# A fused Mamba and attention block on one core: the Mamba phase of the next element runs beside the attention phase of this one, by one static interleaving of their steps on every engine

## The chip, the cores and the metric

The kernel runs on 1 core of one Trainium2 chip. The metric is the device time in microseconds (us) of one execution, which handles a batch of 16 elements. A core has five engines that run their own instruction lists in order: PE (matrix multiply, with its weight loads shown as PEld), DVE (vector), ACT (activation functions), POOL (a second, slower vector engine) and SP, which here only issues DMA transfers. They meet through semaphores: an instruction waits until a counter has reached a value, and whatever stands behind it on its engine waits too.

## What is computed

For each of 16 elements a sequence of 1152 tokens (128 of text, 1024 of an image) with 128 features runs through two phases. The second needs the result of the first, and no element needs another.

```python
h = tok(x) @ W + pe; h = concat([h, txt])          # 1152 x 128
# phase 1, "Mamba": two layers on layernorm(h)
for l in range(2):
    xin, z = split(m @ Wi[l])                       # 256 channels each
    xs = silu(causal_conv4(xin) + cb)
    dt, B, C = split(xs @ Wx[l])                    # B, C: 16 states
    delta = softplus(dt @ Wdt[l] + bdt)
    s[t] = exp(delta[t] * A) * s[t-1] + delta[t] * xs[t] * B[t]   # 256 x 16 states, over t
    y = (sum over the 16 states of s[t] * C[t]) + xs * D
    m = layernorm(y * silu(z) @ Wo[l] + m) * g + b
h = h + m
# phase 2, "attention": on x = layernorm(h)
# a router picks 1 of 4 experts for a spatial and for a temporal (causal) attention,
# a cross attention (queries spatial, keys and values temporal) follows, then an MLP;
# each of the three attentions has 8 heads of 16, with a softmax over 1152 keys
h = h + ffn(x)
```

## The kernel before

Everything is written out by hand with semaphores. Each engine has one loop over the 16 elements (`Fori(0, B)`), and its body holds the whole of an element: first Mamba, then attention. Features or channels lie on the 128 partitions, tokens along the free dimension.

**Mamba.** After the set-up of a layer (convolution, projections, softplus) come 32 steps: 16 states times two halves of 576 tokens, for both channel groups at once. A step is: PE spreads a row of B over the partitions (L486) and a row of C (L492); DVE multiplies B in (`drives`, L838); ACT makes the decay exp(delta*A) (L682) and copies C from PSUM (L687); DVE runs the recurrence as two scans of 576 columns (L865); POOL multiplies the state by C (L1032); PE adds that to y in PSUM by a product with the identity (L476).

**Attention.** It is done for three attentions in turn (`a` = 0 spatial, 1 temporal, 2 cross), each in four pairs of heads. Queries and keys are split into three bf16 parts that go to DRAM and come back stacked (L347, L353). Each pair needs two passes over the scores. The first finds the largest score of each query: PE makes a block of scores (`max`, L554) and DVE reduces it (L960; for the first pair ACT and a scan, L715 and L957, help). The second makes the scores again (`exp`, L586), with the maximum already subtracted inside the product; ACT takes the exponential (L737), and PE multiplies by the values (`weigh`, L604). `ORDER` lists these steps, with the first pass of the next pair beside the second pass of this one.

PSUM has 8 banks of 128 x 512 f32. A block of the first pass is one bank of 384 columns and rotates over three banks (seven for the first pair, `MAX_BANK`); the second pass rotates over two places of two banks, in the last pair over three (`SCORE_BANKS`). So PE fills one place while DVE or ACT reads another:

```python
MAX_BANK = [(5, 6, 7, 0, 1, 2, 3)[i % 7] if pair == 0 else 5 + i % 3
SCORE_BANKS = [(2 * (i % 2) if pair < PAIRS - 1 or i < 2 else (0, 2, 5)[i % 3])
```

Attention ends with the division by the softmax sums (L612, L620, L1006), the output projections, a layer norm and the MLP.

Of the kernel before, what the change touches and what calls it, by code (L numbers as in the profile page):

```python
# [20 lines left out]
TH = T // 2  # L30
TQ = TH // 2
EPS = 1e-5
SMALL_E = 2.0 ** -10
LAG = 3
OUTS = 4
# [4 lines left out]
ATT = 3  # L40
AW = 6 * P + 3


_F32 = [
    ("tok_w", D), ("pe", IMG), ("wi", L * 512), ("conv_b", L * U),
    ("wx", L * U * SR), ("wdt", L * 256), ("bdt", L * U), ("a_log", L * U * NS), ("d_skip", L * U),
    ("wo", L * U * D), ("ln_g", L), ("ln_b", L), ("r_w1", D), ("r_b1", 1), ("r_w2", 2 * EXP),
    ("r_b2", 2 * EXP), ("norms", 6), ("expert", EXP * 2 * AW), ("cross", AW), ("m_w1", 4 * D),
    ("m_b1", 4), ("m_w2", 4 * D), ("m_b2", 1), ("mean_mat", P), ("identf", P), ("sum_row", 4),
    ("masks", 2), ("eps", 1), ("conv_w", L * TAPS * 256),  # L50
# [3 lines left out]
for _name, _w in _F32:  # L54
# [1074 lines left out]
```

## Time and profile before

| | |
|---|---|
| time, median of 3 runs | 21229.03 us (21226.74 to 21245.93) |
| span of the profiled execution | 21216.4 us |
| PE busy, share of the span | 14863.9 us, 70% |
| DVE | 12641.2 us, 60% |
| ACT | 7701.9 us, 36% |
| POOL | 2716.4 us, 13% |

The span runs from the first to the last instruction of the profiled execution; its own time outside the span is not shown, and the median of the runs lies 12.6 us above the span. Busy time is a mean over stages with different limits: no engine is busy all the time, and which one holds a stage up is read from that stage.

### The profile page before, as it was taken

How to read it: one execution, taken by the hardware profiler on the slowest of the kernel's cores; microseconds unless marked ns; L12 is line 12 of the kernel's file. 1: busy time of each engine (PE TensorE's matmuls, PEld its weight loads, DVE VectorE, ACT ScalarE, POOL GpSimd, SP SyncE). 2: the span in 40 equal slices, each digit the busy share in tenths (PEclk: the TensorE clock that was granted, in tenths of full speed). 3: DMA queues.
4: the chain of work that ended last, by engine and by line, in shares of the span. 5: the costliest groups of instructions: out<-in, count | busy, mean ns of one | idle time of the engine just before them, and what ended most of it. 6: DMA issues, size and time to landing. Idle time of an engine off the chain costs nothing. (4 is left out here: it accounts for less than half of the span.)

```text
span 21216.4 us, 219693 instructions
## 1 busy us (share of the span) xinstructions
PE 14863.9 (70%) x68704; PEld 7313.5 (34%) x68800; DVE 12641.2 (60%) x17596; ACT 7701.9 (36%) x10354; POOL 2716.4 (13%) x1028
## 2 busy tenths in 40 slices
PE   5776767767677676776767767677676776767767
PEld 3333333333333333333333333333333333333333
DVE  7556474664746647466474664746647466474664
ACT  3333433334333343333433334333343333433333
POOL 2011020110201102011030110301103011030110
PEclk8887878878788787887878878788787888878888
DMA  0100101001010010100101001010010100101001
GB/s 19 21 12 11 22 2 21 12 11 21 2 21 12 11 21 2 21 12 11 21 2 21 12 11 21 2 21 12 11 21 2 21 12 11 21 2 25 8 11 22
DMA packets 133492, 294.89 MB, mean 14 GB/s; under 512 B 15603, under 2 KB 17651, under 8 KB 131907
## 3 DMA queue, kind: packets, MB, share of 16 engines
q1 hardware_dynamic: 132342, 280.37, 7.5%
q8 instruction: 622, 10.19, 0.2%
q14 instruction: 528, 4.33, 0.1%
HBM read 183.23 MB, written 94.43 MB: 13 GB/s over the span
## 5 line engine op out<-in xcount | busy, mean ns | idle before, releaser
L1032 POOL TENSOR_TENSOR arena<-arena 128x1152 f32<-128x1152 f32 x1024 | 2716.2, 2653 | 17698.2 <-DVE arena L865 17698.2
L960 DVE TENSOR_REDUCE arena<-PS 128x1 f32<-128x384 f32 (+2 forms) x7872 | 3686.9, 527 | 1567.0 <-PE PS L554 892.3
L476 PE MATMUL PS<-arena,W 128*128 128x288 f32 x8192 | 2972.2, 520 | 809.2 <-POOL arena L1032 492.3
L737 ACT ACTIVATE arena<-PS 128x768 f32<-128x768 f32 (+2 forms) x3456 | 2629.3, 781 | 2076.2 <-PE PS L586 1718.2
L554 PE MATMUL PS<-arena 96*128 96x384 bf16 (+2 forms) x9216 | 2744.4, 362 | 698.0 <-DMA arena<-parts_dram 299.0
L682 ACT ACTIVATE arena<-arena,a_neg 128x576 f32<-128x576 f32 x2048 | 1475.6, 767 | 3388.1 <-DVE arena L865 3191.6
L476 PEld LDWEIGHTS PS<-arena,W 128*128 128x128 f32 x8192 | 1901.8, 244 | 1713.7 <-POOL arena L1032 837.7
L604 PE MATMUL PS<-arena 128*32 128x384 f32 (+2 forms) x13824 | 2192.7, 490 | 89.6 <-DVE arena L998 66.5
L586 PE MATMUL PS<-arena 99*128 99x384 bf16 (+2 forms) x9216 | 2161.8, 325 | 0.0
L554 PEld LDWEIGHTS PS<-arena 96*128 96x128 bf16 x9216 | 907.0, 101 | 2328.1 <-DVE arena L960 1226.1
L486 PE MATMUL PS<-arena,CB 96*128 96x288 bf16 x2048 | 469.1, 314 | 1729.9 <-DVE cen L838 579.7
L998 DVE TENSOR_TENSOR arena<-PS,rstd 64x384 f32<-64x384 f32 x512 | 281.7, 550 | 1933.9 <-ACT rstd L729 1932.4
L417 PE MATMUL PS<-CB 128*128 128x512 bf16 x2016 | 609.7, 473 | 1094.0 <-DMA arena<-parts_dram 1078.1
L865 DVE TENSOR_TENSOR_SCAN arena<-arena,sq 128x576 f32<-128x576 f32 x704 | 1375.1, 1992 | 0.0
L865 DVE TENSOR_TENSOR_SCAN arena<-arena,rstd 128x576 f32<-128x576 f32 x672 | 1335.1, 2025 | 0.0
L865 DVE TENSOR_TENSOR_SCAN arena<-arena,cen 128x576 f32<-128x576 f32 x672 | 1321.0, 2004 | 0.0
L586 PEld LDWEIGHTS PS<-arena 99*128 99x128 bf16 x9216 | 715.9, 98 | 1673.1 <-ACT arena L737 619.8
L410 PE MATMUL PS<-arena,W 128*128 128x384 f32 (+2 forms) x2304 | 941.2, 569 | 292.5 <-DVE arena L852 96.8
L737 ACT ACTIVATE rstd<-PS 128x768 f32<-128x768 f32 (+2 forms) x1152 | 903.7, 784 | 464.5 <-PE PS L586 453.6
L604 PE MATMUL PS<-rstd,arena 128*32 128x384 f32 (+2 forms) x4608 | 962.5, 497 | 26.8 <-DVE arena L998 26.8
L486 PEld LDWEIGHTS PS<-arena,CB 96*128 96x128 bf16 x2048 | 127.5, 100 | 2236.7 <-DVE sq L838 736.4
L957 DVE TENSOR_TENSOR_SCAN cen<-PS,cen 128x384 f32<-128x384 f32 x336 | 317.9, 946 | 856.6 <-PE PS L554 433.4
(162 smaller groups left out, 15278.6 us busy)
## 6 DMA issues: line engine op xcount, KB each, us to landing
arena<-parts_dram SPq DMA_DIRECT2D x576, 288.0 KB, 9.6
parts_dram<-arena SPq DMA_DIRECT2D x288, 288.0 KB, 8.6
arena<-arena SPq DMA_DIRECT2D x576, 4.5 KB
outT<-result_sb SPq DMA_DIRECT2D x16, 576.0 KB, 3.3
W<-params SPq DMA_DIRECT2D x1, 6039.0 KB
arena<-consts SPq DMA_DIRECT2D x1, 2240.0 KB
arena<-xT SPq DMA_DIRECT2D x16, 116.0 KB
arena<-params SPq DMA_DIRECT2D x1, 1024.0 KB
```

What stands on the lines that cost most here:

```text
L410: x = mm(PS[0:rows, 3 * n + c, 0:C3], lhsT, rhs[:, c * C3:(c + 1) * C3], start=(i == 0), stop=(i == len(pairs) - 1))
L417: mm(PS[:, 4, :], ident, CB[:, 3 * P:3 * P + 512], start=True, stop=True)
L476: x = mm(PS[:, 2 * u + q, 0:TQ], identf, outs[:, r % OUTS, u, q * TQ:(q + 1) * TQ], start=(n == 0), stop=(n == NS - 1))
L486: x = mm(PS[:, 4 + q, 0:TQ], pick[:, n, :], bc_parts[0:96, t0 + q * TQ:t0 + (q + 1) * TQ], start=True, stop=True)
L554: x = mm(dst, q_stack[0:KQ, h, qb * P:(qb + 1) * P], k_stack[0:KQ, h, c * C3:c * C3 + cols], start=True, stop=not diag)
L586: x = mm(PS[:, bank, s:C3], k_stack[0:KQ + 3, h, kb * P:(kb + 1) * P], q_stack[0:KQ + 3, h, qc * C3 + s:(qc + 1) * C3], start=True, stop=n ...
L604: x = mm(PS[o:o + 32, 4, s:C3], v_aug[:, kb, 2 * pair + j, :], wts[n % 4][:, j, s:C3], start=(kb < sets), stop=(kb >= keys - sets))
L682: A(decay[:, r % 2, u, :], delta[:, u, t0:t0 + TH], ACT.Exp, scale=a_neg[:, col:col + 1]).then_inc(S["decay_ready"], 1)
L737: A(wts[n % 4][:, :, s:C3], PS[:, SCORE_BANKS[n]:SCORE_BANKS[n] + 2, s:C3], ACT.Exp).then_inc(S["weights"], 1)
L865: nc.vector.tensor_tensor_scan(state[:, r % 3, u, :], decay[:, r % 2, u, :], drive[r % 3][:, u, :], init, ALU.mult, ALU.add).then_inc(S["s ...
L960: nc.vector.tensor_reduce(max3[:, pair, qb, j, c:c + 1], PS[:, MAX_BANK[m], 0:cols], AX.X, ALU.max).then_inc(S["max_read"], 1)
L1032: nc.gpsimd.tensor_tensor(outs[:, r % OUTS, :, :], state[:, r % 3, :, :], cc, ALU.mult).then_inc(S["out_ready"], 1)
```

## The change

The kernel is rewritten so that the steps of the two phases are two lists, `M_ORDER` (Mamba) and `A_ORDER` (attention). `merged` makes one list of them: it always takes the next step from the list of which the smaller share of its total weight is done. Every engine walks the same merged list and does its part of each step. The Mamba phase of element 0 runs alone first, the loop runs 15 times over attention of element b beside Mamba of element b+1, and the attention of element 15 runs alone at the end.

For both phases to have their buffers at once, memory is divided anew. In PSUM, Mamba has banks 0 to 2; attention has one place of two banks for all its helper products, the first pass among them (`AUX0`), one place of two banks for the scores of the second pass (`SCORE0`) and one bank for the weighted values. Attention works in quads of four heads (`q` = 0 to 5: temporal, spatial, cross, two each); a step of the first pass fills the two banks with blocks of two heads, and one DVE instruction reduces both.

The Mamba steps change too: 48 steps a layer of 384 tokens in place of 32 of 576; C comes by DMA from DRAM, spread over the partitions, in place of PE and ACT; POOL multiplies in place and saves the last state for the next piece (DVE did that); y is summed by four products of 64 x 64 tiles.

```diff
+AUX0, SCORE0, VALUE = 3, 5, 7
-MAX_BANK = [(5, 6, 7, 0, 1, 2, 3)[i % 7] if pair == 0 else 5 + i % 3
-            for a in range(ATT) for pair in range(PAIRS) for i in range(len(max_units(a == 1)))]
+def weight(step):
+    what = step[0]
+    if what == "scan":
+        return 2.1
+    if what == "drive":
+        return 1.0
+    if what == "top":
+        return 0.95 if TURN[step[1] // 2] != TEMPORAL else 0.7
...
+    if what == "exp":
+        return 0.9
+    return 1.9
+def merged(first, second):
+    total = [sum(weight(s) for s in o) for o in (first, second)]
+    done, at, order = [0.0, 0.0], [0, 0], []
+    while at[0] < len(first) or at[1] < len(second):
+        i = 0 if at[1] >= len(second) or (at[0] < len(first) and done[0] / total[0] <= done[1] / total[1]) else 1
+        step = (first, second)[i][at[i]]
+        order.append(("AM"[i], step))
+        done[i] += weight(step)
+        at[i] += 1
+    return order
+HEAD = A_ORDER.index(("lcopy", 3, 1)) + 1
+PROLOGUE = [("M", s) for s in M_ORDER]
+BODY = [("A", s) for s in A_ORDER[:HEAD]] + merged(A_ORDER[HEAD:], M_ORDER)
+EPILOGUE = [("A", s) for s in A_ORDER]
...
+            program(PROLOGUE, None, (None, 0))
+            with pe.Fori(0, B - 1) as b:
+                program(BODY, (b, 0), (b, 1))
+            program(EPILOGUE, (None, B - 1), None)
...
+                    elif what == "max":
...
+                        pe.wait_ge(S["aux_read"], at(ea, "aux_read", AUX[step]))
...
+                        for j in range(2):
+                            dst = PS[:, AUX0 + j, 0:cols]
...
+                    elif what == "exp":
...
+                        pe.wait_ge(S["weights"], at(ea, "weights", n))
...
+                    elif what == "top":
...
+                        dve.wait_ge(S["aux_full"], aux_filled(ea, ("max", q, i)))
+                        reduce(max3[:, qb, 2 * p:2 * p + 2, c], PS[:, AUX0:AUX0 + 2, 0:cols], AX.X, ALU.max).then_inc(S["aux_read"], 1)
...
+                    for i in range(2):
+                        for j in range(2):
+                            rows, cols = slice(64 * i, 64 * i + 64), slice(64 * j, 64 * j + 64)
+                            x = mm(PS[cols, i, 0:C3].rearrange("p (u t) -> p u t", u=U), identf[rows, rows],
+                                   state[rows, r % RING, :, j * HC:(j + 1) * HC], start=(n == 0), stop=(n == NS - 1))
```

What stands on DVE in the middle of Mamba's steps, before: a drive (`TENSOR_TENSOR`, B times the input, read from PSUM) and two scans (printed as `SCALAR_TENSOR_TENSOR`), and nothing else.

```order
L838 TENSOR_TENSOR cen<-arena,PS 128x1152 [waits state_ready,b_bcast]
L859 REGISTER_ALU
L865 SCALAR_TENSOR_TENSOR arena<-arena,rstd 128x576 [waits out_ready,input_ready,decay_ready]
L865 SCALAR_TENSOR_TENSOR arena<-arena,rstd 128x576
L834 REGISTER_ALU
```

DVE goes from the scans straight to the next drive. The same engine in the change, in the second layer's steps beside the first pass of a cross quad: `L1114` is a block of the first pass (two banks of scores of two heads, read from PSUM; it waits for PE's `aux_full`), `L1022` the drive, `L1033` the scans.

```order
L1114 TENSOR_REDUCE max<-PS 128x2 [waits aux_full]
L1113 REGISTER_ALU
L1114 TENSOR_REDUCE max<-PS 128x2 [waits aux_full]
L1019 REGISTER_ALU
L1022 TENSOR_TENSOR ring<-dx,PS 128x768 [waits y_sum,b_bcast]
L1113 REGISTER_ALU
L1114 TENSOR_REDUCE max<-PS 128x2 [waits aux_full]
L1113 REGISTER_ALU
L1114 TENSOR_REDUCE max<-PS 128x2 [waits aux_full]
L1033 SCALAR_TENSOR_TENSOR ring<-ring 128x384 [waits input_ready,decay_ready]
L1033 SCALAR_TENSOR_TENSOR ring<-ring 128x384
L1113 REGISTER_ALU
```

Between two Mamba instructions of DVE now stand reduces of the attention, here two to four; some of them follow directly on another reduce.

On PE, in the first and second pass of an attention, before: `L554` fills one bank of the first pass, `L604` weighs values, `L586` makes the scores of a unit of the second pass.

```order
L554 MATMUL PS<-arena 128x384 [waits max_read]
L596 REGISTER_ALU
L604 MATMUL PS<-arena 32x384 [waits weights]
L604 MATMUL PS<-arena 32x384
L586 MATMUL PS<-arena 128x384 [waits weights]
L586 MATMUL PS<-arena 128x384
L550 REGISTER_ALU
```

PE in the change, in the first pass of a cross quad: `L685` fills both banks of the one helper place and waits until DVE has read them (`aux_read`); `L604` (a new line of that number) spreads B, and `L527` sums y in 64 x 64 tiles.

```order
L685 MATMUL PS<-k_stack,big 128x384 [waits aux_read]
L685 MATMUL PS<-k_stack,big 128x384
L597 REGISTER_ALU
L604 MATMUL PS<-bc_parts,CB 128x384 [waits out_ready,input_ready]
L527 MATMUL PS<-ring,W 64x384 x4
L680 REGISTER_ALU
```

Both lists held a wait for the reader; before, `max_read` was for the block three or more earlier, now `aux_read` is for the block just before. Between two fills stands Mamba's work of a step, where the merged list has a step there.

PE in the change where quad 3 (the second spatial one) or 5 is in its second pass: `L711` makes the scores of a unit into the one score place, `L729` weighs the values of a pair of units.

```order
L711 MATMUL PS<-big,k_stack 128x384 [waits weights]
L711 MATMUL PS<-big,k_stack 128x384
L729 MATMUL PS<-big,v_aug 32x384 [waits weights]
L729 MATMUL PS<-big,v_aug 32x384 x3
L706 REGISTER_ALU
```

Each `L711` waits for the exponential just before it (`weights`), where it waited for the second or third before it.

## Rows read from the trace of the kernel before

**Rows 1.** The profile's page: busy us by engine, share of the span, instructions.

```profile
PE 14863.9 (70%) x68704; PEld 7313.5 (34%) x68800; DVE 12641.2 (60%) x17596; ACT 7701.9 (36%) x10354; POOL 2716.4 (13%) x1028
```

**Rows 2.** Single lines of DVE, with first and last start: element begins, Mamba ends, element ends.

```profile
L789 DVE COPY h<-arena x16: 226/227/228, 50.9 to 19893.9; 128x128 f32<-128x128 f32 x16
...
L881 DVE TENSOR_TENSOR h<-h,h_pad x16: 1359/1359/1360, 603.1 to 20444.7; 128x1152 f32<-128x1152 f32 x16
...
L1019 DVE SCALAR_TENSOR_TENSOR result_sb<-PS,W,h x16: 1417/1418/1419, 1363.1 to 21211.7; 128x1152 f32<-128x1152 f32 x16
```

**Rows 3.** Windows of one element: Mamba, head of attention, attention, MLP; busy us by engine.

```profile
core 0: us, PE busy (x) PEld busy (x) DVE busy (x) ACT busy (x) POOL busy (x), PEclk, DMA share, GB/s
...
5330.00:5880.00 550.00, 349.39 (x1084) 199.91 (x1083) 416.25 (x308) 182.59 (x241) 169.76 (x64) 0.79 0.00 0
5880.00:5970.00 90.00, 40.12 (x147) 27.91 (x146) 32.50 (x56) 11.45 (x12) 0.00 (x0) 0.65 0.37 60
5970.00:6600.00 630.00, 499.15 (x2898) 198.59 (x2903) 327.02 (x718) 277.19 (x385) 0.00 (x0) 0.87 0.11 18
6600.00:6655.00 55.00, 42.06 (x160) 30.87 (x160) 11.91 (x15) 10.16 (x9) 0.00 (x0) 0.75 0.01 4
```

**Rows 4.** Timeline of DVE and POOL in Mamba's steps: start, duration, instruction.

```profile
5411.99 2.60 DVE L865 TENSOR_TENSOR_SCAN arena<-arena,sq 128x576 f32<-128x576 f32 x2
...
5467.73 1.35 DVE L838 TENSOR_TENSOR sq<-arena,PS 128x1152 f32<-128x1152 f32 x1
5469.00 3.84 DVE L865 TENSOR_TENSOR_SCAN arena<-arena,cen 128x576 f32<-128x576 f32 x2
...
5467.74 2.63 POOL L1032 TENSOR_TENSOR arena<-arena 128x1152 f32<-128x1152 f32 x1 [2.68 <-DVE arena L865]
```

**Rows 5.** Groups by line and shape: count, busy us, mean ns of one.

```profile
L960 DVE TENSOR_REDUCE arena<-PS 128x1 f32<-128x384 f32 x7104 | 3494.6, 546 | 900.9 <-PE PS L554 892.3 <-PE PS L557 3.8
L737 ACT ACTIVATE arena<-PS 128x768 f32<-128x768 f32 x3168 | 2495.4, 808 | 1909.2 <-PE PS L586 1718.2 <-PE PS L589 177.4
L838 DVE TENSOR_TENSOR sq<-arena,PS 128x1152 f32<-128x1152 f32 x352 | 471.7, 1340 | 19.8 <-PE PS L486 12.1 <-issue 5.6
L957 DVE TENSOR_TENSOR_SCAN cen<-PS,cen 128x384 f32<-128x384 f32 x336 | 317.9, 946 | 856.6 <-PE PS L554 433.4 <-ACT cen L715 422.4
L960 DVE TENSOR_REDUCE arena<-PS 128x1 f32<-128x128 f32 x384 | 107.8, 281 | 656.1 <-PE PS L557 656.1
L869 DVE COPY arena<-arena 128x2 f32<-128x2 f32 x512 | 86.7, 169 | 17.6
```

**Rows 6.** Timeline at handovers: DVE to PE, PE to DVE, two 384-column score products.

```profile
5420.12 1.35 DVE L838 TENSOR_TENSOR sq<-arena,PS 128x1152 f32<-128x1152 f32 x1
5421.53 0.42 PE L486 MATMUL PS<-arena,CB 96*128 96x288 bf16 x2 [0.20 <-DVE sq L838]
...
5343.75 4.21 PE L433 MATMUL PS<-W,stats 128*128 128x128 f32 x18 [1.50 <-DVE stats L779]
5347.99 1.35 DVE L782 TENSOR_TENSOR h_pad<-cen,PS 128x1152 f32<-128x1152 f32 x1 [4.30 <-PE PS L433]
...
6517.59 0.82 PE L586 MATMUL PS<-arena 99*128 99x384 bf16 x2
```

**Rows 7.** PE's timeline: value products in four 32-column tiles, next product, y's sums.

```profile
6507.99 0.85 PE L604 MATMUL PS<-arena 128*32 128x384 f32 x8
6508.77 0.50 PE L586 MATMUL PS<-arena 99*128 99x384 bf16 x2
...
5443.88 2.21 PE L476 MATMUL PS<-arena,W 128*128 128x288 f32 x8 [0.42 <-POOL arena L1032]
```

**Rows 8.** Waits (us in total, times, longest), and timeline from a quad's maxima to its scores.

```profile
PE PS L417 <- DMA arena<-parts_dram: 1078.1, 48, 23.5
...
5998.05 1.12 ACT L721 ACTIVATE arena<-PS 6x1152 bf16<-6x1152 f32 x1 [5.79 <-PE PS L563]
...
6003.80 0.49 PE L586 MATMUL PS<-arena 99*128 99x384 bf16 x2
```

More of the change, by code:

```diff
@@ L171, in scores_before @@
-def scores_before(n, first):
-    return next((m for m in range(n - 1, first - 1, -1) if SCORE_BANKS[m] == SCORE_BANKS[n]), None)
-PER["scores"] = PER["weights"] = PER["weights_used"] = sum(N_SCORES)
-PER["max_scores"], PER["max_copied"], PER["max_read"] = sum(N_MAX), COPIES[-1], READS[-1]
-PER["tops_kept"] = GROUPS[-1]
-PER["heads_read"] = ATT * PAIRS * 3
-READ_COPIES = [sum(halves(a == 1, qc) == 2 for a in range(ATT) for pair in range(PAIRS) for qc in range(3)
-                   if (a, pair, qc) < (a1, p1, q1)) for a1 in range(ATT) for p1 in range(PAIRS) for q1 in range(3)]
@@ L182, with mamba_order, norm @@
-PER["heads_copied"] = READ_COPIES[-1] + 1
-PER["max_split"] = PER["max_turned"] = PER["max_rows"] = ATT * PAIRS
-PER["max_rows_in"] = ATT * PAIRS * 3 * 16
-PER["dve_step"] = 123
+KEPT_COLS = F32_AT["wi_x"][0]
+BF_COLS = 3 * P + NS * P
+def mamba_order():
+    order = [("load",), ("emb",), ("emb_add",)]
+    def norm(i):
+        return [("cen", i), ("cen_copy", i), ("var", i), ("dev", i), ("rstd", i), ("spread", i), ("norm", i)]
+    order += norm(0)
+    for l in range(L):
+        if l > 0:
+            order.append(("affine", l))
+        order += [("conv", l, 0), ("silu_x", l, 0), ("conv", l, 1), ("silu_x", l, 1), ("dbc", l), ("dt_rows", l), ("bc_rest", l),
+                  ("bc_mid", l), ("bc_parts", l), ("dt", l, 0), ("abs", l, 0), ("dt", l, 1), ("abs", l, 1),
+                  ("log", l), ("small", l, 0), ("z", l, 0), ("delta", l, 0), ("silu_z", l, 0), ("small", l, 1), ("z", l, 1),
+                  ("delta", l, 1), ("silu_z", l, 1), ("first", l), ("drive", l, 0)]
+        for r in range(STEPS):
+            if r % NS == LAG and r > NS:
+                order.append(("gate", l, r // NS - 1))
+            order.append(("scan", l, r))
+            if r + 1 < STEPS:
+                order.append(("drive", l, r + 1))
+        order += [("sums", l), ("gate", l, CH - 1)] + norm(l + 1)
+    return order + [("affine", L)]
@@ new lines, with first_unit @@
+M_ORDER = mamba_order()
+A_ORDER = attention_order()
+AUX_STEPS = ("lcen", "lvar", "lspread", "r1", "r2", "proj", "v", "max", "turn", "denom", "inv_spread", "join", "fc1", "fc2")
+AUX = {}
+for _s in A_ORDER:
+    if _s[0] in AUX_STEPS:
+        AUX[_s] = len(AUX)
+SLOT_STEPS = ("emb", "cen", "var", "spread", "conv", "z", "dbc", "dt")
+SLOT = {}
+for _s in M_ORDER:
+    if _s[0] in SLOT_STEPS:
+        SLOT[_s] = len(SLOT)
+def first_unit(q):
+    return sum(len(score_units(TURN[p // 2])) for p in range(q))
@@ L1106, in constants @@
 def constants():
[L1108 to L1109 removed]
+    pick = np.zeros((P, NS, P), np.float32)
+    for n in range(NS):
         pick[[n, 32 + n, 64 + n], n, :] = 1.0
```

1647 lines of the change are left out of this document (900 added, 747 removed).

## The prediction

> **What bounds the kernel now.** I read the page first: PE is busy 70% of the span, DVE 60%, and no engine is full [rows 1]. A mean over the span doesn't say why, so I cut one element into stretches. Three DVE lines mark the cuts: an element begins at L789, its Mamba ends at L881, its attention at L1019 [rows 2]. From the last element, Mamba takes 20444.7 - 19893.9 = 551 us and the attention phase 21211.7 - 20444.7 = 767 us; an element comes every (21211.7 - 1363.1)/15 = 1323 us. The windows say what fills them [rows 3]. In Mamba DVE is busy 416 of 550 us and POOL 170; in the 90 us head of the attention phase nobody is; in the 630 us of attention PE is busy 499 and DVE 327. Each phase leaves idle what the other needs. Over the element DVE sums to 788 us and PE to 931 us, of 1323.
>
> The timeline of Mamba's steps shows its limit [rows 4]. Before POOL has work a pair of scans takes 2.60 us; beside POOL it takes 3.84, while the drive, which reads PSUM, keeps its 1.35 us although POOL runs all through it. The scans stand until POOL is done: POOL's product of 2.63 us and its wait of 2.68 for the next pair of scans are the whole step, 5.3 us; 64 of them are 340 of the 551 us.
>
> **The change, part by part.** The time becomes 13 us around the span, 51 us before the first element [rows 2], Mamba alone once, 15 loops, and attention alone once. My sum is made against the span of 21216.4 us; the median lies 13 us above it, and I keep that 13.
>
> *Mamba alone.* The steps become 96 of two scans of 384 columns (0.946 each, as the other scan of that width takes [rows 5]), and POOL's product falls to 2.63 x 768/1152 = 1.75 us. With 0.15 for saving the state on POOL, which no row shows there (DVE's copy takes 0.17 [rows 5]; nothing to 0.3 moves the sum by 2 us a loop at most, as it lies beside attention), a step is 1.89 + 1.75 + 0.15 = 3.8 us: 96 x 3.8 = 365 in place of 340, so 551 + 26 = 577 us.
>
> *DVE's work in a loop.* Counted from the built order, by durations of [rows 5]. First-pass blocks: 288, of which 264 reduce 768 columns, 12 reduce 512 and 12 reduce 256. A reduce costs 281 ns at 128 columns and 546 at 384, so 1.035 ns a column: 0.94, 0.68 and 0.41 us, in sum 261. Scans: 192 x 0.946 = 182. Drives: 96 x 1.340 x 768/1152 = 86. All else (set-up, norms, splits, gates) is some 85 widths of 1152 columns at 1.34 = 114, and 90 narrow ones of 0.17 = 15. The sum is 658 us, against 788: the scans no longer stand behind POOL, since a drive and mostly two or more reduces come between two scans, and POOL's 1.9 us lie beside them.
>
> No row has a reduce beside POOL. Below, it costs nothing, as the drive shows; above, it stands like a scan, 96 x 1.75 = 168 us a loop. I take nothing: the reduce reads PSUM alone, so the drive is its nearest row. The Trainium skill's page "SBUF — State Buffer" (section "Who interferes with whom") says that a DVE instruction with two SBUF inputs and a POOL instruction that reads SBUF lock each other out, and that a reduce never does. By that page the cost is nothing too; by the scans' row taken alone the loop would be 168 us longer.
>
> *Refills.* This is the price of the change. Both passes of attention now have one place each in PSUM, so PE can refill only after the reader is done. After a reduce DVE waits for the handover to PE (0.06: drive ends 5421.47, product starts 5421.53), for two products of 384 columns (0.50 at the full clock [rows 7], 0.82 at half), and for 0.03 back [rows 6]: 0.59 to 0.91 us. At the attention stretch's granted clock of 0.87 [rows 3], a quarter of the time at half, that is 0.67. In the loop's DVE order 167 of the 288 reduces stand directly behind another reduce; the others have a scan or a drive ahead, which covers the refill. 167 x 0.67 = 112 us (99 to 152). Mamba alone has none; attention alone has 282, 189 us.
>
> *Stretches in which DVE has too little.* Here both lists wait for something else.
> - The head: 90 us with 33 of DVE [rows 3], up to 24 of them waiting for the stacks from DRAM [rows 8], before a quad's first scores. Mamba's set-up beside it gives DVE some 10 us more and lengthens it somewhat: 75 us idle.
> - The second passes of quads 3 and 5 have no first pass beside them. A unit costs ACT 0.81 [rows 5] and the same refill, 1.48 us; 54 units are 80 us. Quad 3 shares PE with layer 2's set-up, 42 f32 products, two passes each of 2.21/8 x 384/288 = 0.37 us [rows 7] = 31 us, mostly in the way: 105 us with 25 of DVE. Quad 5 runs beside ten Mamba steps: 88 with 28. Idle: 140.
> - Divisions, joins, the cross queries' way through DRAM: 50.
> - From a quad's maxima to its first scores at quads 0 and 4: 6003.80 - 5998.05 = 5.8 us [rows 8], and the splitting ahead of it 3: 18.
> - The MLP: 55 us with 12 of DVE [rows 3], with Mamba's last norm beside it: 27.
>
> They are 310 us; these are estimates, and I keep 200 to 420. **A loop is 658 + 112 + 310 = 1080 us.**
>
> *Attention alone* has DVE's 326 us of attention work, 189 of refills and the same holes, wider where Mamba filled them: 75, 2 x 78, 50, 18, 43 and some 13 of single waits: 870 us, against 767 before.
>
> *Does PE hold it up instead?* Its 931 us [rows 3] lose y's sums, 64 x 2.21 = 141, and gain 96 x 0.85 = 82, if the 64 x 64 tiles run beside each other as the four 32-column tiles do, eight passes in 0.85 us [rows 7]: 872 of 1080. It is next in line. If the tiles run in turn, a sum costs 2.21 x 384/288 = 2.95, 202 us a loop more, and PE is as long as the loop. I take 0.85, since the row with tiles is the nearer one. ACT's 482 us [rows 3] lose the copies of C and gain little.
>
> *Transfers.* C comes in 96 DMAs a loop from SP's queue, behind waits for the stacks' transfers. The ring holds three steps ahead, 3 x 1080/96 = 34 us, more than the longest wait for such a transfer, 23.5 [rows 8]; hidden, and 10 us a loop if not.
>
> **Sum:** 13 + 51 + 577 + 15 x 1080 + 870 = 17,711 us; I predict 17,710.
>
> **The rivals.** With everything but the loop at 1511 us:
> - *The holes close* (17%): Mamba's steps fill DVE wherever attention leaves it, and the loop is near DVE's work and refills, 770, up to 960; at 900 the time is 15,010 us. For it: the merged list keeps both phases moving all the time. Against it: each engine is in order, so a Mamba step behind a waiting attention step waits too.
> - *The tiles run in turn, or changing between tile shapes costs PE* (15%): the loop follows PE, some 1190, up to 1314: at 1190, 19,360 us. For it: no row has 64 x 64 tiles, and the order changes shapes twice a step. Against it: between 128 x 32 tiles and whole products the timeline has no gap, 6507.99 to 6508.77 for eight passes [rows 7]. The Trainium skill's "TensorEngine Tiling (Array Packing)" (section "Key Properties") says that a change of mode drains the engine, and that tiles run in parallel. No run here shows the first, and it is the rule that speaks against this change.
> - *Slower than before* (7%): the in-order lists make the phases take turns, a late step of one holding the other on all engines, so that the loop is attention alone and Mamba alone in a row, 870 + 577 = 1447: 23,216 us. It decides where the loop passes (21,229 - 1511)/15 = 1314, that is, where less than 133 of Mamba's 577 us are hidden. For it: one place in PSUM leaves no slack. Against it: the two limits differ, a scan is what hides a refill.
> - *No change* (1%): it would need the loop at 1314 by chance.
>
> **How the numbers follow.** My case has 60%: loops from 960 to 1150, 15,900 to 18,760 us. The range that leaves out 2 in 10 cuts into the closed holes below and into PE's case above: 15,000 to 19,900 us. What this kernel's measurement can tell from no change is about 0.2%, 42 us. Faster takes all cases but the last two: 0.92; same 0.01; slower 0.07.
>
> **What would show it.** Right: an element every 1080 us or so; scans near 0.95 us with little standing behind POOL; reduces of about 0.94 with idle time of 0.6 to 0.7 before them, released by PE; exponentials alone every 1.5 us in quads 3 and 5; DVE busy 60% and PE 75 to 80%, POOL 17%. Wrong: y's sums of 2 us and more, reduces of 2 us beside POOL, POOL waiting for C's transfers, or PE waiting for one phase's data while the other phase's is ready.

## The result, and the profile after

The changed kernel takes 20,656.13 us (median of 3 runs, 20,630.37 to 20,680.29): 0.973 of the time before, interval 0.971 to 0.9745. Faster it is, but by 573 us where 3,519 were forecast, and outside the range (15,000 to 19,900 us). The profiled span is 20,628.4 us; in it PE's granted clock falls from a mean of 0.821 to 0.706.

The page of the changed kernel: PE keeps its 70%, though the change leaves it less to do, and DVE falls from 60% to 51% [rows 1]. PEclk is the granted clock in 40 slices, in tenths of 2.4 GHz (5 is the lower level, 1.2 GHz).

```profile
PE 14454.8 (70%) x69864; PEld 5614.0 (27%) x69864; DVE 10615.9 (51%) x12565; ACT 7295.8 (35%) x10076; POOL 3093.1 (15%) x2596
...
PEclk6677776677767777667777677776667776777766
```

An attention phase begins at POOL's sum of h (L1186) and ends at DVE's last result (L1150). Their groups, with first and last start, answer to [rows 2]:

```profile
L1186 POOL TENSOR_TENSOR hA<-h,h_pad x16: 2615/2617/2622, 624.1 to 19572.2; 128x1152 f32<-128x1152 f32 x16
L1150 DVE SCALAR_TENSOR_TENSOR xt<-PS,W,hA x32: 817/818/820, 1877.8 to 20624.4; 128x576 f32<-128x576 f32 x32
```

Mamba alone ends at 624 (forecast 51 + 577 = 628). A loop is (19572.2 - 624.1)/15 = 1263.2 us (forecast 1080), attention alone 20628.4 - 19572.2 = 1056 (forecast 870). The miss is 15 x 183 in the loops and 186 in the attention alone: the same size with Mamba beside it and without.

One loop, cut at the end of each quad's maxima and at the last read of each quad's second pass, in windows (answers to [rows 3]). In order: head (with the start of quad 0's first pass); first pass of quad 0; its second pass with 1's first; 1 with 2; 2 with 3; rest of 2; **second pass of quad 3 alone**; joins; **first pass of quad 4**; 4 with 5; rest of 4; **second pass of quad 5**; MLP.

```profile
core 0: us, PE busy (x) PEld busy (x) DVE busy (x) ACT busy (x) POOL busy (x), PEclk, DMA share, GB/s
9466.50:9571.00 104.50, 68.97 (x241) 42.90 (x240) 39.52 (x59) 36.42 (x37) 0.00 (x0) 0.73 0.30 52
9571.00:9632.60 61.60, 23.96 (x88) 8.91 (x88) 37.80 (x47) 1.13 (x1) 0.00 (x0) 0.53 0.04 13
9632.60:9729.80 97.20, 71.84 (x386) 26.27 (x383) 55.81 (x72) 33.50 (x53) 17.93 (x18) 0.64 0.07 18
9729.80:9904.20 174.40, 130.27 (x686) 44.53 (x683) 123.47 (x140) 61.59 (x101) 45.75 (x44) 0.70 0.19 47
9904.20:10066.10 161.90, 129.10 (x715) 50.05 (x712) 107.47 (x130) 63.73 (x91) 30.89 (x18) 0.80 0.13 28
10066.10:10097.50 31.40, 27.68 (x121) 15.58 (x119) 4.35 (x4) 15.08 (x17) 0.00 (x0) 0.94 0.15 43
10097.50:10229.50 132.00, 94.74 (x394) 26.93 (x394) 24.96 (x23) 65.89 (x77) 0.00 (x0) 0.63 0.04 7
10229.50:10272.00 42.50, 24.95 (x128) 16.13 (x128) 22.45 (x26) 16.40 (x24) 10.94 (x10) 0.83 0.58 108
10272.00:10380.50 108.50, 59.22 (x193) 11.69 (x193) 74.86 (x86) 8.96 (x16) 17.90 (x18) 0.50 0.07 20
10380.50:10503.20 122.70, 96.25 (x587) 29.19 (x586) 96.70 (x114) 61.14 (x90) 31.92 (x32) 0.86 0.10 28
10503.20:10512.80 9.60, 7.19 (x38) 1.79 (x35) 8.53 (x8) 4.14 (x7) 4.53 (x5) 0.50 0.08 24
10512.80:10628.70 115.90, 91.22 (x466) 25.66 (x466) 29.67 (x34) 56.34 (x79) 17.51 (x10) 0.69 0.06 18
10628.70:10729.70 101.00, 70.40 (x322) 47.41 (x323) 29.81 (x45) 31.52 (x41) 16.07 (x8) 0.79 0.15 57
sum 1263.20, PE 895.78 PEld 347.04 DVE 655.39 ACT 455.84 POOL 193.44; mean PE 68.91 PEld 26.70 DVE 50.41 ACT 35.06 POOL 14.88
```

DVE's work is 655 us as forecast (658); what is wrong is the idle time, length less DVE's busy time: 608 in place of 422. The clock column tells of a kernel that before ran its attention at 0.87 [rows 3]: here most of it lies between 0.50 and 0.86.

The windows begin 28 us behind this loop's own sum (9438.1; the next is at 10707.3), so the first row lacks 28 us of the head and the last holds 22 us of the next one. And this is one loop of 15. Over all of them the stretches keep their length within some 3 us (standard deviation), but for quad 5's second pass: 110.3 us on the mean, deviation 4.9, from 101.1 us to the 115.9 shown here. DVE's longest waits in the same loop (us in total, times, longest):

```profile
DVE max L1114 <- PE PS L685: 194.1, 168, 8.3
DVE ring L1022 <- PE PS L604: 73.4, 12, 13.7
DVE heads_o L1139 <- PE PS L746: 59.6, 8, 34.4
DVE inverse L1134 <- PE PS L737: 44.3, 4, 23.6
DVE max L1114 <- PE PS L688: 39.8, 29, 9.3
```

For blocks of the first pass (L685, L688) DVE waits 194.1 + 39.8 = 234 us, 197 times, 1.19 us on the mean; forecast were 167 waits of 0.67. Sorted, in the same trace, by what stands ahead of the reduce on DVE: 167 refills directly behind another reduce, as many as forecast, wait 166 us (0.99 on the mean, 0.92 in the middle); 25 refills behind a scan or a drive wait 36 us, where none was forecast; and 5 waits, 32 us, are for the first block of a quad, which is no refill. The timeline of quad 4's first pass in the attention alone shows one at its barest (answers to [rows 6]):

```profile
20232.58 0.82 PE L685 MATMUL PS<-k_stack,big 96*128 96x384 bf16 x2 [1.05 <-DVE max L1114]
20233.44 0.96 DVE L1114 TENSOR_REDUCE max<-PS 128x2 f32<-128x768 f32 x1 [0.92 <-PE PS L685]
...
20234.46 0.82 PE L685 MATMUL PS<-k_stack,big 96*128 96x384 bf16 x2 [1.05 <-DVE max L1114]
20235.31 0.96 DVE L1114 TENSOR_REDUCE max<-PS 128x2 f32<-128x768 f32 x1 [0.92 <-PE PS L685]
```

PE waits for DVE, DVE for PE, and PE's two products take 0.82 us, the half-clock figure: a unit is 1.87 us.

### The profile page after: what moved, and what is told of

Same layout as the page of the kernel before. It is cut to its first block, busy times and chain, and to the rows that moved or that the text cites. A ratio compares the mean times of both kernels' runs of the same rounds, so it can differ in the third digit from the quotient of the medians.

```text
span 20628.4 us, 213360 instructions
## 1 busy us (share of the span) xinstructions
PE 14454.8 (70%) x69864; PEld 5614.0 (27%) x69864; DVE 10615.9 (51%) x12565; ACT 7295.8 (35%) x10076; POOL 3093.1 (15%) x2596
## 4 chain that ended last, share of the span: by engine, by line
PE 51%; DVE 22%; issue 10%; ACT 8%; DMA 4%; SPq 1%; DVEq 0%; POOL 0%; ACTq 0%; POOLq 0%
DVE max L1114 12%; PE PS L685 12%; PE PS L711 8%; PE PS L729 8%; PE PS L506 6%; PE PS L527 5%; ACT big L894 4%; DVE ring L1033 4%; PE PS L513 3%; DVE ring L1022 2%; DMA big<-parts_dram 2%; PE PS L746 1%; PE PS L531 1%; PE PS L737 1%; PE PS L604 1%
## 5 line engine op out<-in xcount | busy, mean ns | idle before, releaser
L1114 DVE TENSOR_REDUCE max<-PS 128x2 f32<-128x768 f32 (+2 forms) x4608 | 4246.2, 921 | 3864.9 <-PE PS L685 3194.2
L894 ACT ACTIVATE big<-PS 128x768 f32<-128x768 f32 (+2 forms) x4608 | 3609.3, 783 | 7083.2 <-PE PS L711 5769.4
L685 PE MATMUL PS<-k_stack,big 96*128 96x384 bf16 (+2 forms) x9216 | 3088.3, 423 | 3363.6 <-DVE max L1114 2990.6
L711 PE MATMUL PS<-big,k_stack 99*128 99x384 bf16 (+2 forms) x9216 | 2918.0, 403 | 1137.2 <-ACT big L894 952.3
L1182 POOL TENSOR_TENSOR ring<-ring 128x768 f32<-128x768 f32 x1536 | 2775.6, 1807 | 3289.6 <-DVE ring L1033 3201.1
L729 PE MATMUL PS<-big,v_aug 128*32 128x384 f32 (+2 forms) x18432 | 2572.9, 643 | 5.6 <-ACT big L894 2.1
L685 PEld LDWEIGHTS PS<-k_stack,big 96*128 96x128 bf16 x9216 | 643.9, 107 | 6320.9 <-DVE max L1114 5403.2
L788 ACT ACTIVATE ring<-delta,a_neg 128x384 f32<-128x384 f32 x3072 | 1704.4, 605 | 1836.2 <-DVE ring L1033 1820.5
L527 PE MATMUL PS<-ring,W 64*64 64x384 f32 x12288 | 2171.6, 689 | 0.0
L1033 DVE TENSOR_TENSOR_SCAN ring<-ring,last 128x384 f32<-128x384 f32 x2048 | 2065.3, 1050 | 107.8 <-ACT ring L788 65.9
L1022 DVE TENSOR_TENSOR ring<-dx,PS 128x768 f32<-128x768 f32 x1536 | 1449.0, 943 | 1034.6 <-PE PS L604 1010.1
L711 PEld LDWEIGHTS PS<-big,k_stack 99*128 99x128 bf16 x9216 | 840.5, 111 | 3215.5 <-ACT big L894 2260.3
L1033 DVE TENSOR_TENSOR_SCAN ring<-ring 128x384 f32<-128x384 f32 x1024 | 1006.3, 1024 | 27.4 <-DVE ring L1022 6.8
L604 PE MATMUL PS<-bc_parts,CB 96*128 96x384 bf16 x1504 | 648.7, 431 | 296.9 <-DVE ring L1022 275.8
L729 PEld LDWEIGHTS PS<-big,v_aug 128*32 128x32 f32 x18432 | 420.0, 124 | 1142.8 <-issue 991.1
L527 PEld LDWEIGHTS PS<-ring,W 64*64 64x64 f32 x12288 | 464.9, 168 | 564.3 <-issue 557.4
L506 PE MATMUL PS<-h_pad,conv_wi 128*128 128x384 f32 x1536 | 523.5, 497 | 43.1 <-ACT h_pad L806 21.5
```

The source lines that it names most:

```text
L506: x = mm(PS[0:rows, c, 0:C3], lhsT, rhs[:, c * C3:(c + 1) * C3], start=(i == 0), stop=(i == len(pairs) - 1))
L527: x = mm(PS[cols, i, 0:C3].rearrange("p (u t) -> p u t", u=U), identf[rows, rows], state[rows, r % RING, :, j * HC:(j + 1) * HC], start=(n ...
L604: mm(PS[:, 2, 0:C3], pick[:, n, :], bc_parts[0:96, k * C3:(k + 1) * C3], start=True, stop=True).then_inc(S["b_bcast"], 1)
L685: x = mm(dst, q_stack[0:KQ, r, 2 * p + j, qb * P:(qb + 1) * P], k_stack[0:KQ, r, 2 * p + j, c * C3:c * C3 + cols], start=True, stop=not diag)
L711: x = mm(PS[:, SCORE0 + j, s:C3], k_stack[0:KQ + 3, r, h, kb * P:(kb + 1) * P], q_stack[0:KQ + 3, r, h, qc * C3 + s:(qc + 1) * C3], start= ...
L729: x = mm(PS[32 * h:32 * h + 32, VALUE, s:C3], v_aug[:, kb, 4 * (q % 2) + h, :], wts[:, (n + h // 2) % 4, h % 2, s:C3], start=(kb == 0), st ...
```

## The experiments

My theory after reading: the single places cost more than I priced, because they make PE wait in short bursts and the clock goes down with it. The rivals: PE's own list (y's sums, weighs) is the bound; or the two phases disturb each other. All kernels were timed against the kernel before. The loop is the distance of the first and the last sum on POOL, divided by 15, as above; the last column but one is the attention alone.

| kernel | median us | ratio to before | loop | alone | clock |
|---|---|---|---|---|---|
| changed kernel | 20,656 | 0.971 to 0.9745 | 1263 | 1056 | 0.706 |
| e1_warm | 20,293 | 0.954 to 0.9575 | 1244 | 1026 | 0.761 |
| e3_halves | 19,493 | 0.917 to 0.920 | 1196 | 930 | 0.721 |
| e4_apart | 26,421 | 1.243 to 1.249 | 1647 | 1071 | 0.608 |
| e5_no_sums | 21,091 | 0.992 to 0.995 | 1294 | 1061 | 0.629 |
| e6_warm_more | 20,171 | 0.949 to 0.952 | 1236 | 1027 | 0.810 |
| e7_halves_warm | 19,042 | 0.895 to 0.898 | 1171 | 910 | 0.827 |
| e8_both | 18,795 | 0.884 to 0.887 | 1154 | 860 | 0.736 |
| e9_both_warm | 18,686 | 0.879 to 0.882 | 1144 | 842 | 0.834 |
| e10_idle_sums | 21,146 | 0.993 to 0.997 | 1298 | 1067 | 0.707 |
| e11_weigh_late | 20,578 | 0.968 to 0.972 | 1259 | 1060 | 0.710 |
| e12_both_warm_tops | 18,590 | 0.875 to 0.878 | 1144 | 824 | 0.786 |

### e1_warm: extra products while PE would wait

```diff
                         x.then_inc(S["aux_full"], 1)
+                        if q in (0, 4):
+                            for _ in range(12):
+                                mm(PS[:, VALUE, C3:512], ident, ident, start=True, stop=True)
```

> Behind each fill of the first-pass place in quads 0 and 4 (90 units an element, where no second pass runs beside) PE makes 12 extra bf16 products of 128 columns into spare columns of the value bank; nobody reads them. Theory: the single places make PE wait in short bursts, and the granted clock falls to half for it; with the extra products the clock rises there from 0.50, the two products take 0.5 us in place of 0.82, a unit 1.55 us in place of 1.87, so 90 x 0.32 = 29 us an element and some 20,200 us in all. Rival A: the clock is held down by something else than PE's waiting; it stays at 0.50, and the extra 12 x 0.107 = 1.3 us make the unit 2.2 us: some 21,100 us. Rival B: these stretches are covered by the Mamba steps beside them: no change of the time, 20,650 us, though the unit in the last element falls.

Measured 20,293 us, 363 less, for more work. The timeline of the same pass in the attention alone, a few units in:

```profile
19939.30 0.50 PE L685 MATMUL PS<-k_stack,big 96*128 96x384 bf16 x2 [0.38 <-DVE max L1117]
...
19939.63 0.83 PE L692 MATMUL PS<-CB 128*128 128x128 bf16 x12
19939.83 0.96 DVE L1117 TENSOR_REDUCE max<-PS 128x2 f32<-128x768 f32 x1 [0.59 <-PE PS L685]
...
19940.85 0.50 PE L685 MATMUL PS<-k_stack,big 96*128 96x384 bf16 x2 [0.38 <-DVE max L1117]
```

The two products take 0.50 us in place of 0.82, DVE's wait is 0.59 in place of 0.92, the unit 1.55 in place of 1.87, as expected. In a loop, joins and quad 4's first pass together go from 150.4 to 138.0 us, at a clock of 0.59 and then 0.94, and quad 0's first pass from 83.3 to 77.9, at 0.56 and then 0.83 (windows of the changed kernel, then of this one):

```profile
10229.00:10379.40 150.40, 83.36 (x313) 27.08 (x313) 96.23 (x110) 25.83 (x40) 28.84 (x28) 0.59 0.22 45
9548.20:9631.50 83.30, 33.20 (x116) 12.39 (x116) 50.84 (x61) 2.26 (x2) 0.00 (x0) 0.56 0.08 16
```

```profile
10140.10:10278.10 138.00, 97.45 (x961) 67.26 (x961) 95.59 (x110) 25.80 (x40) 28.87 (x28) 0.94 0.24 50
9462.40:9540.30 77.90, 53.04 (x548) 41.87 (x545) 50.83 (x62) 2.26 (x2) 0.00 (x0) 0.83 0.09 18
```

On the mean of the 15 loops the first goes from 150.4 to 138.1 and quad 0's pass from 84.1 to 78.1: 18 of the 19 us that a loop gained, where 29 were expected. Quad 5's second pass got no extra products, and it shows why one loop is not enough to compare. In this kernel's loop it takes 101.2 us at 0.85, and 115.9 at 0.69 in the loop of the changed kernel shown above. But the changed kernel's third loop has 101.1 at 0.85 as well (its window, then this kernel's), and the means of the 15 loops are 110.3 and 108.7:

```profile
4215.30:4316.40 101.10, 75.10 (x466) 21.57 (x466) 30.73 (x36) 55.97 (x78) 18.06 (x10) 0.85 0.08 20
```

```profile
10413.60:10514.80 101.20, 75.11 (x466) 21.62 (x466) 30.79 (x36) 55.99 (x79) 18.07 (x10) 0.85 0.07 20
```

Shown: with products in the place of PE's waiting the clock in these two passes rises, and they are on the path. Rivals A and B fall.

### e3_halves: the first pass in two places

```diff
-            steps += [("max", q, i), ("top", q, i)]
+            for j in range(2):
+                steps += [("max", q, i, j), ("top", q, i, j)]
...
-                        pe.wait_ge(S["aux_read"], at(ea, "aux_read", AUX[step]))
+                        pe.wait_ge(S["aux_read"], at(ea, "aux_read", AUX[step] - (i > 0 or j > 0)))
...
-                        reduce(max3[:, qb, 2 * p:2 * p + 2, c], PS[:, AUX0:AUX0 + 2, 0:cols], AX.X, ALU.max).then_inc(S["aux_read"], 1)
+                        reduce(max3[:, qb, 2 * p + j:2 * p + j + 1, c], PS[:, AUX0 + j, 0:cols], AX.X, ALU.max).then_inc(S["aux_read"], 1)
```

(In the merged list each half of such a reduce weighs 0.55 in place of 0.95 for the whole, or 0.4 in place of 0.7, so that order changes a little too; the attention alone has no merged order.)

> The first pass goes head by head: one product of 384 columns, one reduce of 384, banks 3 and 4 in turn, so that PE refills one bank while DVE reads the other; 576 reduces in place of 288. Theory (the refill of the single place is the miss): in quad 4's first pass alone two heads take 2 x 0.55 + 0.1 = 1.2 us in place of 1.87; over the element 60 to 120 us less, some 19,000 to 19,700 us. Rival A (PE's own order is the bound in the stretches with both passes): only quads 0 and 4 gain, 90 x 0.65 = 58 us, and the other 198 units pay some of the 0.14 us that two narrow reduces cost more than a wide one: 20,000 to 20,300 us. Rival B (DVE's work is the bound): 288 x 0.14 = 40 us an element more, 21,300 us.

Measured 19,493 us: 67 us less a loop, 126 in the attention alone. DVE's waits for blocks of the first pass fall, in one loop, from 234 to 132 us (us in total, times, longest), while DVE's work rises from 655 to 672:

```profile
DVE max L1114 <- PE PS L685: 101.6, 66, 7.0
DVE max L1114 <- PE PS L688: 30.2, 24, 10.7
```

The clock hardly moves (0.721). So the single place of the first pass is the largest part of the miss that one edit gives back, 67 of 183 us a loop, and rivals A and B fall: all stretches with both passes but the last got shorter, not only quads 0 and 4.

### e4_apart: no interleaving

```diff
-BODY = [("A", s) for s in A_ORDER[:HEAD]] + merged(A_ORDER[HEAD:], M_ORDER)
+BODY = [("A", s) for s in A_ORDER[:HEAD]] + [("A", s) for s in A_ORDER[HEAD:]] + [("M", s) for s in M_ORDER]
```

> Only the list of a loop is changed: behind the head come all attention steps, then all Mamba steps of the next element, no interleaving; places in PSUM and instructions as in the changed kernel. Theory (the attention phase itself got longer, by its single places, whether Mamba runs beside it or not): a loop is 1056 + 573 = 1629 us, 26,100 us in all, and the overlap hides 366 us an element. Rival (what Mamba does beside it is what lengthens attention): alone, attention goes back toward the 767 us of before, a loop is some 1340 to 1400 us and the time 22,000 us or so.

Measured 26,421 us, a loop of 1647: the two phases in a row, a little over their sum. Its trace has the sums that open an attention, and the two last results of the first loop:

```profile
L1186 POOL TENSOR_TENSOR hA<-h,h_pad x16: 2613/2616/2622, 621.4 to 25330.0; 128x1152 f32<-128x1152 f32 x16
...
L1150 DVE SCALAR_TENSOR_TENSOR xt<-PS,W,hA x2: 817/817/817, 1662.2 to 1667.3; 128x576 f32<-128x576 f32 x2
```

In its first loop the last result stands at 1667.3 us, 1046 after the sum that opens the attention at 621.4, though no Mamba step runs beside it; Mamba isn't what lengthens it. The interleaving is worth 1647 - 1263 = 384 us an element; the forecast had 870 + 577 - 1080 = 367. Of the 384, 1056 - 767 = 289 go back to the longer attention, and 573 - 551 = 22 to the longer Mamba phase.

### e5_no_sums and e10_idle_sums: less work for PE, and filler in its place

```diff
+                            wide = HC if n in (0, NS - 1) else 1
...
-                                   state[rows, r % RING, :, j * HC:(j + 1) * HC], start=(n == 0), stop=(n == NS - 1))
+                                   state[rows, r % RING, :, j * HC:j * HC + wide], start=(n == 0), stop=(n == NS - 1))
```

> The products that sum y over the states are cut to 2 of 384 columns in 14 of 16 states (y is left incomplete), so 1.41 us of PE a step falls to some 0.2: 84 x 1.2 = 100 us of PE less an element. Theory (refills and score waits at half clock bound the attention, the sums stand in their way only now and then): 20 to 50 us an element, 19,900 to 20,350 us. Rival A (PE is full in the stretches with both passes, and the 64x64 tiles are what lengthened the loop): about the whole 100 us, 19,150 us. Rival B: the sums hide, 20,650 us.

Measured 21,091 us: 435 us *more*, for some 100 us less of PE's work an element. None of the three cases had that. PE's busy time rises from 14,455 to 14,681 us, and the clock falls from 0.706 to 0.629. So the kernel with filler in the place of the sums:

```diff
+                        if 0 < n < NS - 1:
+                            for _ in range(8):
+                                mm(PS[:, i, C3:512], ident, ident, start=False, stop=False)
```

> As the kernel with the y sums cut to 2 columns in 14 of 16 states (21,091 us at a granted clock of 0.629), but in the place of each cut sum PE makes 16 extra bf16 products of 128 columns into spare columns of the two banks, 0.85 us at the full clock, about what a sum takes. Theory (the cut kernel is slower because PE works less and the clock falls): the clock comes back to 0.70 or more and the time to 20,000 to 20,700 us, though PE does more. Rival (the cut sums let the Mamba steps run ahead and collide with attention; the clock is a side effect): the extra products change nothing or cost their PE time, 21,000 to 21,800 us.

Measured 21,146 us at 0.707: the clock came back and the time didn't. My expectation failed, and the time is the rival's. The stretch of quads 2 and 3, in windows of one loop of e5_no_sums and then of e10_idle_sums:

```profile
10140.90:10314.90 174.00, 146.08 (x712) 57.36 (x712) 108.27 (x126) 63.73 (x91) 30.90 (x18) 0.61 0.13 26
```

```profile
10205.60:10368.30 162.70, 132.56 (x968) 69.35 (x968) 107.75 (x126) 63.72 (x91) 30.90 (x18) 0.85 0.13 28
```

Over the 15 loops it takes 162.7 us at 0.80 in the changed kernel, 169.0 at 0.64 without the sums, and 161.6 at 0.86 with filler: there the loss comes and goes with the clock, 6 of the 31 us that a loop lost. The MLP has 78.0 us at 0.83, 87.3 at 0.68 and 81.2 at 0.82, so 6 more come back; quads 4 and 5 have 124.5 at 0.85, 134.1 at 0.70 and 131.2 at 0.85, 3 more. Elsewhere the filler costs what it brings: quads 0 and 1 go from 95.8 without the sums to 101.9, quads 1 and 2 from 176.7 to 181.1, quad 4's first pass from 110.1 to 117.6. So about 15 of the 31 us go with the clock. That the rest is the clock's is not shown, and the rival, Mamba's steps running ahead and colliding with attention, stays open for it. What both kernels show is that y's sums are not a cost one gets back by leaving them out: without them no stretch with both passes got shorter by more than 1.5 us.

### e6_warm_more, e7_halves_warm: filler behind the weighs too

```diff
                         x.then_inc(S["weighed"], 1)
+                        if kb + 1 < keys:
+                            for _ in range(6):
+                                mm(PS[:, VALUE, C3:512], ident, ident, start=False, stop=False)
```

> The changed kernel with the 12 extra products behind each first-pass fill of quads 0 and 4, and 6 more (128 columns, bf16) behind each weigh but the last of a query chunk, in all quads. Theory (clock): what PE loses to the extra products, some 126 x 0.32 = 40 us an element at the full clock, it gets back since its own work beside them goes from 0.6 to 0.8 of the clock to 0.9 and more; a loop of 1150 to 1200 us, 18,800 to 19,700 us in all, and a granted clock of 0.9. Rival (PE's order): the extra products stand ahead of refills and y sums, 126 x 0.32 to 0.64 us an element more than the kernel with the products in quads 0 and 4 alone: 20,900 to 21,500 us.

> First pass head by head in two banks, with 3 extra products behind each fill of quads 0 and 4 and 6 behind each weigh. Theory: both costs go, the refill by the second place and the half clock by the extra products; 18,400 to 18,900 us against 19,493 of the second place alone. Rival (PE's order): with PE already busy 75% the extra products only lengthen its list: 19,500 to 20,400 us.

Measured 20,171 and 19,042 us. Both lie between the theory and its rival: the clock reaches 0.81 and 0.83, not 0.9, and the filler behind the weighs buys 122 us over e1_warm. On the mean of the 15 loops of e6_warm_more the lone second passes fall: quad 3's from 131.8 to 122.0 us (clock 0.62 to 0.81), quad 5's from 110.3 to 101.7 (0.75 to 0.92). The stretches with both passes grow a little: 97 to 98, 174 to 176, 163 to 165 and 125 to 128. Filler is worth its time where PE waits, and costs it where PE is the one waited for.

### e8_both, e9_both_warm, e12_both_warm_tops: two places for both passes

```diff
-                steps.append(("exp", q, i))
+                steps += [("exp", q, i, 0), ("exp", q, i, 1)]
...
-                        pe.wait_ge(S["weights"], at(ea, "weights", n))
+                        pe.wait_ge(S["weights"], at(ea, "weights", max(0, 2 * n + j - 1)))
```

> Both passes head by head: the first pass as in the kernel before this one, and the scores too, one product, one exponential of 384 columns, banks 5 and 6 in turn. Theory (single places): quads 3 and 5, whose second pass is alone, lose the wait of 0.92 us a unit, so a unit falls from 1.75 us towards PE's own 0.82 + 0.75 at half clock: 20 to 40 us an element in these two, as much again where both passes run: 18,600 to 19,000 us. Rival A (the stretches are bound by PE's products at half clock, not by the wait): 19,300 to 19,500 us. Rival B (ACT pays for twice as many exponentials): slower than 19,493 us.

> Both passes head by head, with the extra products (3 behind each fill of quads 0 and 4, 6 behind each weigh). Theory: places and clock are the two parts of the miss, so this comes to the loop that was forecast, 1000 to 1100 us: 16,800 to 18,200 us. Rival: DVE's own work, the holes between phases and PE's list stay, and the time stops at 18,500 us or above.

> Both passes head by head (18,795 us), with 3 extra products behind each fill of the first pass in quads 0 and 4 alone, none behind the weighs. Theory (extra products pay only where PE waits anyway; behind the weighs they cost what they give, since that stretch with both passes went from 155 to 166 us in the kernel that has them): the first pass of quad 4 gains 8 us a loop, quad 0 some 3: 18,600 to 18,700 us, at or under the 18,686 of the kernel with both. Rival: the clock carries over into the stretches behind, so that leaving the products out behind the weighs costs quads 3 and 5: 18,700 to 18,850 us.

Measured 18,795, 18,686 and 18,590 us. The second place for the scores takes another 42 us from a loop; on the mean of the 15 loops the lone second passes fall from 128 us in e3_halves to 116 (quad 3) and from 113 to 97 (quad 5). In one loop of e8_both they are:

```profile
9296.00:9411.90 115.90, 92.94 (x384) 26.94 (x382) 24.94 (x23) 68.10 (x129) 0.00 (x0) 0.63 0.07 12
...
9668.40:9765.80 97.40, 82.54 (x457) 26.18 (x457) 30.28 (x35) 58.42 (x131) 18.10 (x10) 0.79 0.07 19
```

Of the filler, what stands in quads 0 and 4 pays (quad 4 with the joins 126 to 120 us), what stands behind the weighs doesn't, as e12_both_warm_tops says by being the fastest: 0.876 of the time before. (Their loops are alike, 1144 us; the difference lies in the attention alone, 842 and 824.) e9_both_warm fell short of its theory: places and clock together do not give back the whole loop that was forecast. In e12_both_warm_tops a loop is 1144 us, 671 of DVE's work and 472 idle, 118 of them for blocks of the first pass, against the forecast's 658, 422 and 112. What remains too small in the sum is the holes: 354 against 310.

### e11_weigh_late: the weigh behind the refill

```diff
+            goal = len(beside) * min(1.0, (i + 1) / (n - reserve))
+            while given < goal and ahead:
+                steps.append(ahead.pop(0))
+                given += 1
             if i >= 2 and i % 2 == 1:
                 steps.append(("weigh", q, i - 3))
```

(The moved lines stood behind the weigh.)

> Only the lists: a weigh (8 passes) stands behind the steps that go beside its unit, the first-pass refill above all, and no longer ahead of them. Theory (a refill waits 1.19 us on the mean and not 0.92, since PE's other products stand ahead of it in order, the weigh most of all): DVE waits less, by up to 0.2 us at 168 refills, 20 to 30 us an element, 20,150 to 20,400 us. Rival A (what the refill no longer waits for, the next scores wait for: the chain through PE is as long): 20,600 to 20,700 us. Rival B: later weights hold up the exponentials, whose buffers come free later: slower, 20,900 us.

Measured 20,578 us, 78 less: rival A but for 4 or 5 us a loop. DVE's waits for blocks of the first pass do fall, from 234 to 210 us, so PE's other products ahead of a refill were part of the 1.19 us; most of that comes back elsewhere: on the mean quads 0 and 1 go from 97 to 81 us, but quads 1 and 2 from 174 to 182 and quad 3's lone pass from 132 to 136.

## Why the prediction was wrong, by its own steps

- **The frame and Mamba alone** were right: 624 against 628. A step takes 3.60 us (3.8); beside POOL a pair of scans stands 2.68.
- **DVE's work in a loop** was right, 655 against 658, and so were its bounds: in the loop a drive takes 0.94, a pair of scans mostly 1.93, and reduces beside POOL keep 0.96. The 168 us that a reduce standing like a scan would have cost didn't come.
- **y's sums** were right at the full clock and only there; over the whole trace a sum takes 1.41 us on the mean. The loop's timeline has, with the spread of B ahead, no gap between the whole product and the tiles, which answers to [rows 7]:

```profile
10655.55 0.32 PE L604 MATMUL PS<-bc_parts,CB 96*128 96x384 bf16 x1
...
10655.81 0.88 PE L527 MATMUL PS<-ring,W 64*64 64x384 f32 x8
...
10663.85 1.56 PE L527 MATMUL PS<-ring,W 64*64 64x384 f32 x8
```

  Eight passes take 0.88 us, forecast 0.85; at half clock 1.56. So the tiles run beside each other, and the rival with tiles in turn (2.95) falls. The Trainium skill's "TensorEngine Tiling (Array Packing)" (section "Key Properties") has both rules, the drain and the tiles in parallel; the second agrees with these rows, and of the first they show no gap.
- **The overlap** was right: 384 us measured, 367 forecast. The turn-taking rival falls with it.
- **Refills: the step that failed.** "At the attention stretch's granted clock of 0.87 ... that is 0.67" took the clock of the kernel before, whose first pass turned over three banks [rows 3, 7], for a kernel whose PE waits for every reduce. The 167 refills directly behind a reduce, as many as I had counted, wait 166 us in place of 112: at 0.92 in the middle they lie at the half-clock end of my own bounds (0.59 to 0.91), and 0.99 on the mean is above them. A refill also waits for whatever stands ahead of it on PE, which I had priced at nothing; the longest of the 167 waits, 8.3 us, has 18 products of Mamba's projections (L506) ahead of it. And 25 refills that a scan or a drive should have covered wait 36 us, again priced at nothing: the longer of these have weighs and y's sums ahead of them on PE. Refills are 202 us in place of 112. In the stretches with a first pass (refills, and the 18 us from maxima to scores) DVE idles 231 us in place of 130.
- **The lone second passes** of quads 3 and 5 idle 107 + 86 = 193 us in place of 140 (107 + 79 on the mean of the loops). A unit was priced at 1.48 us, with the weigh on PE at nothing. In quad 3 it takes 1.40 at the full clock, but two units take 3.99 at half, the weigh of 1.51 standing ahead of every second unit's scores:

```profile
10108.54 0.50 PE L711 MATMUL PS<-big,k_stack 99*128 99x384 bf16 x2 [0.90 <-ACT big L894]
10108.96 0.85 PE L729 MATMUL PS<-big,v_aug 128*32 128x384 f32 x8
10109.94 0.50 PE L711 MATMUL PS<-big,k_stack 99*128 99x384 bf16 x2
...
10116.14 0.82 PE L711 MATMUL PS<-big,k_stack 99*128 99x384 bf16 x2 [0.98 <-ACT big L894]
10116.89 1.51 PE L729 MATMUL PS<-big,v_aug 128*32 128x384 f32 x8
10118.33 0.82 PE L711 MATMUL PS<-big,k_stack 99*128 99x384 bf16 x2
10120.13 0.82 PE L711 MATMUL PS<-big,k_stack 99*128 99x384 bf16 x2 [0.98 <-ACT big L894]
```

  Half a microsecond more for 54 units is 27 us, and quad 3's stretch is 132 us in place of 105. So it is the same wrong clock. The rest of quad 2, 27 us, was not in the sum.
- **The MLP and the head** together idle 71 + 65 = 136 us in place of 102, and the MLP is the one that was too short: cut at the loops' own sums it idles 49 us on the mean, forecast 27; its longest single wait in the loop shown is Mamba's last norm waiting for ACT, 16.9. The joins (20, forecast 50) were over-priced. Together: 101 + 53 + 27 + 34 - 30 = 185, the miss of a loop.
- **Attention alone**, 1056 against 870, has the same error: 282 refills of 0.92 us, 260 in place of 189, are 71 of the 186. In its two lone second passes a unit takes about 2.0 us in place of 1.48, some 53 more. The rest I did not take apart. It falls to 824 in e12_both_warm_tops.
- **C's transfers** are hidden, as said: none of POOL's waits in the loop is put down to a DMA.

What the clock alone is worth in the changed kernel isn't settled in one number. Filler bought 363 and 485 us, its own cost taken off; the second places bought 1,163 and 1,861 with the clock nearly as it was. So the places were the larger part. Also open: why the kernel without y's sums lost 31 us a loop, of which about 15 went with the clock. The fastest kernel's loop still lies 64 us above the forecast, 13 of them DVE's work, 6 waits for blocks and the rest other idle time; what causes that rest is not taken apart.

## What to carry to other kernels

Where a change takes away an engine's second place in PSUM, the price per unit is not the refill alone but the whole round: the refill, at the clock that PE is granted in such a round (here 0.50 in the barest, where 0.87 was taken), and everything else on that engine's list that now stands ahead of it. Take the clock for that from the barest such round in any trace, not from the stretch that is being replaced. Judge an overlap by what it hides and by what each phase loses to make room for it: here 384 us, and 289 and 22. And compare a stretch over all loops of a trace: one here differs by 15 us between loops of the same kernel.

## What the runs showed of the hardware

- Less work made PE slower: with most of y's sums gone its busy time rose from 14,455 to 14,681 us, as the granted clock fell from 0.706 to 0.629.
- Products that nobody needs paid: in quad 4's first pass, where PE waits for DVE's reduce, the granted clock rose from 0.50 to 0.97, the two products went from 0.82 to 0.50 us, and the pass from 110.1 to 97.9 us on the mean of 15 loops. The Trainium skill's "TensorE: Matmul & The Clock Gate" (section "What's actually happening") says that the throttled state is the default and activity releases it; these rows agree.
- The same work takes 101.1 us at a granted clock of 0.85 and 115.9 at 0.69, in two loops of the changed kernel (quad 5's second pass).
- Two reduces of 384 columns in place of one of 768 cost little: over 16 elements all reduces of the first pass are busy 4,591 us in e3_halves and 4,246 in the changed kernel, 22 us an element where 0.14 us a pair would make 40, as back to back they overlap: 8448 of them, of 551 ns each, are busy 4343.6 us, or 514 ns apiece.
